# Windowed attention and a mixture of experts in one kernel: scores of four steps in one batch, a shorter lead of attention

## What was changed

The scores of four steps are one batch every fourth step, over four groups of 32 rows and into four buffers. The transposes, the values and the items share these buffers: the transposes of the first step of four go through `a_psA`, those of the others through `a_psS0`, and the values through `a_psS1`. The values come 7 steps behind the scores and not 4. The experts begin 5 steps after attention and not 12. The items stand at other steps. The copy of x to the output is issued in the routing phase, and the first gathers of expert rows stand ahead of the loop. The last unit's sum into the output is at the last step.

```diff
@@ route_phase, sync
+            sp.dma_start(out.rearrange("b l d -> (b l) d"), x.rearrange("b l d -> (b l) d")).then_inc(m.base_in, 16)
             sp.dma_start(m.raw2[:, :, :], w2[0].rearrange("(c p) d -> p c d", p=P)[:, 0:RAW, :]).then_inc(late_in, 16)
@@ layer_phase
-    LEAD = 12
-    LAG_N, LAG_T, LAG_V, LAG_O, LAG_H, LAG_Y = 2, 3, 4, 5, 6, 2
+    LEAD = 5
+    LAG_N, LAG_T, LAG_V, LAG_O, LAG_H, LAG_Y = 2, 3, 7, 8, 9, 2
-    ITEM_AT = {0: ("x", 0), 3: ("x", 1), 4: ("q", 0), 5: ("k", 0), 6: ("o", 0), 7: ("o", 1), 8: ("q", 1), 11: ("k", 1),
-               12: ("v", 0), 13: ("v", 1)}
+    ITEM_AT = {1: ("q", 1, 0), 5: ("k", 1, 0), 6: ("v", 0, 0), 7: ("v", 1, 0), 9: ("o", 0, -1), 13: ("o", 1, -1),
+               8: ("x", 0, 1), 12: ("x", 1, 1), 14: ("q", 0, 1), 15: ("k", 0, 1)}
+    TAIL = {AT + 8: ("o", 0, UNITS - 1), AT + 9: ("o", 1, UNITS - 1)}
+    SUM_AT = {(u + 2) * STEPS + 2: u for u in range(UNITS - 1)}
+    SUM_AT[AT + 10] = UNITS - 1
-        psS = [ps("a_psS0"), ps("a_psS1")]
-        psP, psO, psA = ps("a_psP"), ps("a_psO"), ps("a_psA")
+        psS = [ps(f"a_psS{i}") for i in range(GRP)]
+        psA = ps("a_psA")
+        psP = [psA, psS[0], psS[0], psS[0]]
+        psO = psS[1]
@@ gpsimd
+            for j in range(UT):
+                gather(0, j)
-                if i == 5 and t % STEPS == 9 and 0 <= t // STEPS - 1 < UNITS:
-                    u = t // STEPS - 1
+                if t in SUM_AT:
+                    u = SUM_AT[t]
                     pool.wait_ge(item_free, n_of["o", 1, u] + 1)
                     if mm >= HC:
                         for j in range(UT):
                             pool.wait_ge(row_out[j], 16 * ((mm - LAG_Y) // HC))
@@ tensor
-            def item_product(item):
+            def item_product(item, t):
                 kind, j, u = item
                 if n_of[item]:
                     pe.wait_ge(item_free, n_of[item])
+                turns = min(t - LAG_T + (1 if t % GRP == 0 else 0), AT)
+                if turns > 0:
+                    pe.wait_ge(pT_done, turns)
             def scores(t):
...
                 if t:
                     pe.wait_ge(max_done, t * BLK)
+                    if t > LAG_T:
+                        pe.wait_ge(pT_done, t - LAG_T)
+                    if t >= LAG_O:
+                        pe.wait_ge(o_free, (t - LAG_O) // GRP + 1 if (t - LAG_O) % GRP == GRP - 1 else (t - LAG_O) // GRP)
                 for j in range(BLK):
                     blk = half * BLK + j
-                    for i in range(2):
-                        c = (s + i) % GRP
+                    for c in range(GRP):
                         rows = slice(32 * c, 32 * c + 32)
-                        ins = pe.matmul(psS[i][:, j * P:(j + 1) * P],
+                        ins = pe.matmul(psS[c][:, j * P:(j + 1) * P],
                                         qz[u % 2][rows, mt, blk, :, :].rearrange("p s t -> p (s t)"),
                                         kT[u % 2][rows, mt, blk * WIN:blk * WIN + 2 * WIN], start=True, stop=True)
-                        if j == BLK - 1:
-                            ins.then_inc(s_done, 1)
+                ins.then_inc(s_done, 1)
-            def turned(a):
+            def turned(t):
+                a = t - LAG_T
                 pe.wait_ge(norm_done, a + 1)
                 if a:
                     pe.wait_ge(pT_done, a)
+                if t % GRP == 0:
+                    if items_before(t):
+                        pe.wait_ge(item_free, items_before(t))
+                else:
+                    pe.wait_ge(max_done, min(t, AT) * BLK)
                 for j in range(BLK):
-                    ins = pe.transpose(psP[:, j * P:(j + 1) * P], pr[:, a % PR, j, :], m.eye[:, :])
+                    ins = pe.transpose(psP[t % GRP][:, j * P:(j + 1) * P], pr[:, a % PR, j, :], m.eye[:, :])
                 ins.then_inc(t_done, 1)
@@ tensor, the loop
-                if t % 2 == 0 and t < AT:
+                if t % GRP == 0 and t < AT:
                     scores(t)
```

More of the change, by code:

```diff
@@ L312, in _, with route_phase @@
             pe.transpose(psB[:, 0:E * HC], raw_b1[:, :], m.eye[0:E * HC, 0:E * HC]).then_inc(b1_t, 1)
-def route_phase(nc, m, xn_dram, w2):
+def route_phase(nc, m, x, xn_dram, w2, out):
     C = K * NT
@@ L565, in _, with layer_phase @@
                                           ALU.mult, ALU.add))
-def layer_phase(nc, m, x, xn_dram, w1, w2, b2, out):
+def layer_phase(nc, m, xn_dram, w1, w2, b2, out):
     UT = L // 2 // P
@@ L634, in layer_phase @@
         o_even, o_free, o_high, o_low = (sem(f"a_o_{n}") for n in ("even", "free", "high", "low"))
-        base_in, sum_out = sem("a_base_in"), sem("a_sum_out")
+        base_in, sum_out = m.base_in, sem("a_sum_out")
         flat = out.rearrange("b l d -> (b l) d")
@@ L649, in item_at @@
                     return "t", k, (mm + back) // HC
+            if t in TAIL:
+                return TAIL[t]
             u, s = t // STEPS, t % STEPS
-            if s not in ITEM_AT:
+            if s not in ITEM_AT or t >= AT:
                 return None
-            kind, j = ITEM_AT[s]
-            u = u - 1 if kind == "o" else u + 1
-            return (kind, j, u) if 0 <= u < UNITS else None
+            kind, j, near = ITEM_AT[s]
+            u += near
+            return (kind, j, u) if (0 if kind == "o" else 1) <= u < UNITS else None
         order = [item_at(t) for t in range(LAST + 1)]
         n_of = {item: n for n, item in enumerate(i for i in order if i)}
+        items_before = lambda t: sum(1 for i in order[:t] if i)
         x_of = {item: n for n, item in enumerate(i for i in order if i and i[0] == "x")}
+        sums_before = lambda t: sum(1 for at in SUM_AT if at < t)
         last_chunk = lambda mm: mm % HC == HC - 1
@@ L706, in _ @@
                 load_b2(e)
-            sp.dma_start(flat, x.rearrange("b l d -> (b l) d")).then_inc(base_in, 16)
             for t in range(LAST + 1):
                 mm, u, s = t - LEAD, t // STEPS, t % STEPS
-                if s == 0 and u + 1 < UNITS:
+                if s == 5 and u + 1 < UNITS:
                     if u:
                         sp.wait_ge(item_free, n_of["k", 1, u] + 1)
-                        sp.wait_ge(s_done, u * STEPS)
+                        sp.wait_ge(s_done, u * (STEPS // GRP))
                     sp.dma_start(kT[(u + 1) % 2][:, :, 0:WIN], kT[u % 2][:, :, UL:UL + WIN]).then_inc(halo_in, 16)
-                if s == 4 and u + 2 < UNITS:
+                if s == 12 and u + 2 < UNITS:
                     sp.wait_ge(item_done, n_of["x", 1, u + 1] + 1)
                     sp.dma_start(xnr[:, :, :], xnv[:, (u + 2) * UT:(u + 3) * UT, :]).then_inc(xn_in, 16)
-                if s == 15 and u + 1 < UNITS:
-                    sp.wait_ge(item_free, n_of["v", 1, u + 1] + 1)
-                    new, old = (u + 1) % 2, u % 2
+                if s == 8 and 0 < u < UNITS:
+                    sp.wait_ge(item_free, n_of["v", 1, u] + 1)
+                    new, old = u % 2, (u - 1) % 2
                     sp.dma_start(vs[new][0:WIN, 0:1, :], va[old][WIN:P, UT - 1:UT, :]).then_inc(shift_in, 16)
@@ L760, in gather_old @@
                         pool.wait_ge(row_out[i], 16 * H)
-                if H:
-                    pool.wait_ge(sum_out, 16 * ((H + 1) // 2))
+                if sums_before(LEAD + H * HC + 6):
+                    pool.wait_ge(sum_out, 16 * sums_before(LEAD + H * HC + 6))
                 pool.indirect_dma_start(ys[:, j, :], None, flat,
@@ L782, in _ @@
                 H, i = mm // HC + 1, mm % HC
-                if 0 <= H < HALVES and i < 2:
+                if 0 < H < HALVES and i < 2:
                     for j in (2 * i, 2 * i + 1):
@@ L821, in _ @@
                     ins.then_inc(exp_done, 1)
+                G = group_at(t, LAG_O)
+                if G is not None:
+                    act.wait_ge(pv_done, G + 1)
+                    if G >= 2:
+                        act.wait_ge(o_low, G - 1)
+                    act.activation(of[:, G % 2, :, :], group_out[:, :, 0, :], ACT.Copy, scale=parity[:, 0:1]).then_inc(o_even, 1)
                 item = order[t - 1] if t else None
@@ L852, in _ @@
                     act.activation(hh[:, mm % HR, :], psF[:, :], ACT.Relu, bias=bias).then_inc(hh_done, 1)
[L853 to L858, removed]
                 G = group_at(t, LAG_H)
@@ L861, in _ @@
                     act.wait_ge(o_free, G + 1)
-                    if G >= STEPS // GRP and G % (STEPS // GRP) == 0:
-                        act.wait_ge(item_done, n_of["o", 1, G // (STEPS // GRP) - 1] + 1)
+                    if G >= STEPS // GRP and G % (STEPS // GRP) < 2:
+                        act.wait_ge(item_done, n_of["o", G % (STEPS // GRP), G // (STEPS // GRP) - 1] + 1)
                     act.activation(o_cols(oTh, G), of[:, G % 2, :, :], ACT.Copy).then_inc(o_high, 1)
@@ L909, in _ @@
                             .then_inc(item_free, 1)
+                G = group_at(t, LAG_O)
```

(47 more changed lines are left out.)

## The computation

```python
xn = _layernorm(x)                                # x: 4 x 1024 x 256
x = x + attn(xn, w_qkv, w_out) + ffn(xn, wg, w1, b1, w2, b2)

def attn(x, w_qkv, w_out):                        # 16 heads of 16, windows of 64
    qkv = (x @ w_qkv).reshape(B, L, 3, 16, 16)
    ...
    scores = jnp.einsum('bhnqd,bhnkd->bhnqk', qb, k_kv) * scale   # own and previous window
    attn = jax.nn.softmax(jnp.where(_band_mask(nb), scores, -1e30))
    ob = jnp.einsum('bhnqk,bhnkd->bhnqd', attn, v_kv)
    ...
    return out @ w_out

def ffn(x, wg, w1, b1, w2, b2):                   # top 2 of 8 experts, capacity 1024
    ...
    h = jax.nn.relu(jnp.einsum('ecm,mh->ech', disp, w1) + b1[:, None, :])   # 256 -> 1024
    y = jnp.einsum('ech,ehm->ecm', h, w2) + b2[:, None, :]                  # 1024 -> 256
    return jnp.sum(gate[..., None] * y[topi, pos_c], axis=1)
```

## Baseline

| | |
|---|---|
| time, median of 3 runs | 742.15 us (740.62 to 743.34) |
| profiled execution | 742.92 us, span 741.1 us |
| TensorE matmul / weight load busy | 93% / 80% |
| VectorE / ScalarE / GpSimd busy | 70% / 66% / 67% |
| chain that ended last | TensorE 75%, GpSimd 5%, issue 4%, DMA 3% |
| scores, first and last start | 67.5 us, 672.8 us |

### Profiler output for the unedited kernel

One profiled execution on the slowest core, in us unless ns is written; L12 is line 12 of the kernel. 1 busy time (PEld: TensorE's weight loads), 2 busy tenths in 40 slices (PEclk: granted clock), 3 DMA queues, 4 the chain that ended last, 5 costly groups with the idle time before them and its releaser, 6 DMA issues.

```text
span 741.1 us, 17527 instructions
## 1 busy us (share of the span) xinstructions
PE 687.9 (93%) x5816; PEld 591.2 (80%) x5817; DVE 519.6 (70%) x1949; ACT 486.1 (66%) x1570; POOL 498.1 (67%) x835
## 2 busy tenths in 40 slices
PE   5655889999999999999999999999999999999984
PEld 3344668888888888888888888888888888887873
DVE  7984676676878677766877687867776777678432
ACT  4654777767677667766776777676776677586421
POOL 4543766857877577767685777757777777678324
PEclk7987699999999999999999999999999999999998
DMA  9825712314422323233331433333322432142021
GB/s 308 262 43 139 247 41 66 96 52 93 117 82 89 80 81 113 81 68 105 104 96 58 93 105 87 88 75 86 110 60 59 104 111 67 59 93 67 29 58 59
DMA packets 60331, 70.97 MB, mean 96 GB/s; under 512 B 12323, under 2 KB 52516, under 8 KB 60176
## 3 DMA queue, kind: packets, MB, share of 16 engines
q1 hardware_dynamic: 46448, 39.99, 18.2%
q0 software_dynamic: 13440, 29.81, 15.6%
q10 hardware_dynamic: 352, 0.04, 0.0%
HBM read 48.28 MB, written 21.23 MB: 94 GB/s over the span
## 4 chain that ended last, share of the span: by engine, by line
PE 75%; POOL 5%; issue 4%; DMA 3%; DVE 1%; ACT 1%; POOLq 0%; DVEq 0%; ACTq 0%; SPq 0%
PE m_psF L50 21%; PE a_psA L50 10%; PE a_psS L1033 9%; PE a_psP L1044 8%; PE m_psY L988 8%; PE m_psY L989 7%; PE m_psY L990 7%; PE a_psO L1060 4%; PE a_psA L1004 3%; POOL a_p L779 2%; DMA out<-a_res 2%; POOL out L769 1%; POOL m_y L763 1%; DMA a_xnr<-xn_scratch 1%; DVE m_y L960 0%
## 5 line engine op out<-in xcount | busy, mean ns | idle before, releaser
L779 POOL TENSOR_SCALAR a_p<-a_p,a_rsum 128x128 f32<-128x128 f32 x512 | 235.4, 501 | 86.3 <-DVE a_rsum L924 85.5
L819 ACT ACTIVATE a_p<-a_p,a_nmax 128x128 f32<-128x128 f32 x512 | 199.5, 396 | 26.5 <-DVE a_nmax L917 26.4
L849 ACT ACTIVATE m_hf<-m_psF,b1T 128x512 f32<-128x512 f32 x128 | 88.0, 688 | 147.9 <-PE m_psF L50 145.5
L917 DVE CUSTOM_DVE_ANT_0 a_p<-a_psS,mask 128x128 f32<-128x128 f32 x512 | 117.5, 284 | 74.5 <-PE a_psS L1033 74.4
L988 PE MATMUL m_psY<-m_w2h,m_hh 128*128 128x256 f32 x512 | 154.7, 302 | 4.7 <-DVE m_y L881 4.7
L989 PE MATMUL m_psY<-m_w2l,m_hh 128*128 128x256 f32 x512 | 144.7, 283 | 0.0
L990 PE MATMUL m_psY<-m_w2h,m_hl 128*128 128x256 f32 x512 | 144.2, 282 | 0.0
L988 PEld LDWEIGHTS m_psY<-m_w2h,m_hh 128*128 128x128 f32 x512 | 96.9, 189 | 11.8 <-issue 11.5
L50 PE MATMUL m_psF<-m_xh,w1h 128*128 128x512 f32 x256 | 105.2, 411 | 0.0
L930 DVE COPY a_pT<-a_psP 128x512 f32<-128x512 f32 x128 | 85.4, 667 | 26.6 <-PE a_psP L1044 26.5
L769 POOL DMA_INDIRECT out<-m_y,row_of x64 | 64.5, 1007 | 58.7 <-DVE m_y L881 46.0
(11 more groups left out here) (187 smaller groups left out, 1307.1 us busy)
## 6 DMA issues: line engine op xcount, KB each, us to landing
raw<-in_L_ffn_w SPq DMA_DIRECT2D x60, 128.0 KB, 2.4
m_raw<-in_L_ffn_w SPq DMA_DIRECT2D x56, 128.0 KB, 2.4
n_xin<-in_L_attn_x SPq DMA_DIRECT2D x8, 512.0 KB, 7.6
xn_scratch<-n_xn SPq DMA_DIRECT2D x8, 512.0 KB, 7.9
out<-a_res POOLq DMA_DIRECT2D x8, 512.0 KB, 5.9
a_xnr<-xn_scratch SPq DMA_DIRECT2D x7, 512.0 KB, 3.7
raw<-in_L_ffn_w SPq DMA_DIRECT2D x1, 1024.0 KB, 10.9
vs<-va SPq DMA_DIRECT2D x4, 256.0 KB, 4.3
```

Of the source, the lines that this page charges most:

```text
L779: ins = pool.tensor_scalar(e, e, rsum[:, a % PR, j:j + 1], 0.0, ALU.mult, ALU.add)
L819: ins = act.activation(e, e, ACT.Exp, scale=-1.0, bias=nmax[:, a % PR, j:j + 1], accum_out=sums[:, a % PR, j:j + 1])
L849: act.activation(hf[:, mm % 2, :], psF[:, :], ACT.Relu, bias=bias)
L917: dve.tensor_tensor_reduce(out=pr[:, a % PR, j, :], in0=psS[a % 2][:, j * P:(j + 1) * P], in1=m.mask[:, band, :], scale=-(DH ** -0.5), sca ...
```

## Timing with the edit

Change in run time: -6.2%.

| | before | changed | |
|---|---|---|---|
| median | 741.64 us (740.62 to 743.34, 4 runs) | 694.96 us (694.7 to 696.3, 4 runs) | ratio 0.9376, 95% interval 0.9354 to 0.9398 |
| profiled execution / span | 742.92 / 741.1 us | 696.3 / 694.5 us | |

The kernel is 46.7 us (6.3%) faster.

A forecast was written before the change was run, and what follows sets the result against it. TensorE was taken to set the pace between about 120 and 670 us. The sum: 742 - 35 (batches) - 6.5 (lead) + 7.5 (tail) + 4 (buffer waits) = 712 us, range 701 to 738.

The forecast's parts named there:

- 35 saved by the batches: Scores on TensorE: a batch of four steps costs about 1.09 us instead of 2.18, so 32 batches save 35 us.
- seven joint steps in the place of seven with experts alone: LEAD 5: seven attention-only (2.9 us) and seven expert-only steps (3.03 us) become seven joint ones of 5.0 us, some 6.5 us less.
- the price of a step with experts alone: Steps after attention has ended: 3.03 us each, used in the sum for the short lead.
- the rival in the same text: Score loads are one 54 ns stream, four groups take 2.18 us, shared buffers cost 19 us: 757 us; chance of slower 0.06.
- waits for the shared buffers: TensorE waits for VectorE's copy of the same step, as probabilities, items and values share buffers with scores: 4 us allowed.
- The tail: End of the kernel: the last output sum, 5.88 us with an issue, follows the last scatter, about 7.5 us more.
- a batch of four costs what a batch of two did: Scores on TensorE: loads of four row groups overlap as those of two do, about 1.09 us a batch instead of 2.18.
- The sum for the lead and the tail: Short lead and kernel end together: 6.5 us gained by the lead, 7.5 us lost at the end.

## Looking back

### Why the prediction was wrong in size

The kernel went from 741.6 to 695.0 us, 46.7 us less where 30 were forecast. The main cause is the scores in batches of four: they bring 39.6 us (695.0 beside the 734.5 us of the kernel with batches of two that has the short lead and the early copy of x too). The short lead together with the early copy brings the other 7.1 us (741.6 to 734.5 with batches of two).

Nearly all of the miss lies between the first and the last product of the experts. By the prediction's terms this stretch was to be 17.2 us shorter (35 saved by the batches, against 13.8 for seven joint steps in the place of seven with experts alone, and 4 for waits). It was 31.8 us shorter. Two terms failed there in size, and a third did not occur.

- **Failed: the price of a step with experts alone.** The prediction took 3.03 us for it, from two starts at the very end of the kernel before, and so charged 7 x (5.0 - 3.03) = 13.8 us for the steps that the short lead makes joint ones. But in the kernel before the last 12 first products start at 680.8 to 724.1 us, 3.9 us apart on average: the last steps of attention still put transposes and values into these steps, and TensorE waits 2.3 us for VectorE in one of them. Seven steps at 5.0 - 3.9 us are about 7.7 us, and 8.3 were measured: from 616.2 to 624.5 us when the lead went from 12 to 5 with batches of two and the early copy. Error: 5.5 us. Transposes, values and the wait in the trace of the kernel before:

```profile
690.34 0.44 PE a_psP L1044 x4
...
694.03 1.01 PE a_psO L1060 x32
...
PE m_psY L988 <- DVE m_y L881: 2.3, 1, 2.3
```

- **Too small: what a batch saves beside its own time.** The prediction counted 35 us. The transposes right behind a batch take 0.59 us and others 0.44 us, and 32 batches fewer save another 0.15 us each, 4.8 us. The trace of the kernel before has these pieces, and the sum left them out, although the rival in the same text put about 5 us on the halved number of batches. Together 39.8 us are 0.31 us a step; the pace fell from 5.04 to 4.74 us. That the whole time agrees too (39.6 us) is partly luck: beside the same kernel with batches of two, the stretch of the experts is 36.9 us shorter and the lead-in before it 4.9, but the end is 3.9 us longer. The Trainium skill (TensorEngine Tiling (Array Packing), section Key Properties) says that a change of tiling mode drains TensorE; the 0.15 us behind each batch fit that, but no run here isolates the drain.
- **Did not occur: waits for the shared buffers.** The prediction allowed 4 us for transposes, values and items that share four buffers with the scores. Between 130 and 640 us TensorE has no idle time in the changed kernel. The waits that were added to the program end before TensorE comes to them.
- **The tail: nearly right in the end, partly by luck.** 7.5 us were forecast for the last sum behind the last scatter, and the stretch from the last expert product to the end grew by 8.7 us (17.0 to 25.7). But the lead, for which they were forecast, brought only 3.9 of them with batches of two (17.9 to 21.8). Another 3.9 came with the batches of four (21.8 to 25.7), whose values come three steps later: the last output projection, at half clock, then holds up the sum as well. With it two steps earlier, the sum's issue follows the scatter's landing after 0.49 us instead of 2.70, and the kernel took 693.8 us, a difference inside the noise.
- **Right: a batch of four costs what a batch of two did.** The prediction held that the loads of four row groups overlap as those of two do, 1.09 us a batch; it is 1.10 us. With the groups taken in pairs inside the same batch it is 1.65 us and the kernel takes 713.0 us; one after the other it is 2.75 us and the kernel takes 747.7 us. The rival, a single stream of loads 54 ns apart, is refuted: in the changed kernel the loads of four groups start 6 to 7 ns apart. The trace of the kernel before had spoken against it already: its sixteen loads come in pairs, 7 ns apart, one pair each 108 to 112 ns, and 54 ns is only the average.
- **Missing from the prediction, though not an error of its sum: the copy of x.** The sum for the lead and the tail, 1 us lost, supposes that nothing new stands in the way of the first expert rows. That nearly holds in the changed kernel, but only because the copy was moved. With the copy's old place and a short lead, the first gathers meet it on the DMA engines: with the changed kernel's copy alone put back, a gather lands after 10.9 us instead of 4.4, TensorE waits 18.1 us for the rows instead of 5.6, and the kernel takes 707.9 us. So the copy's place is worth 12.9 us with batches of four and 9.8 us with batches of two, and nothing with a long lead (741.5 us beside 741.6, and 712.1 beside 711.9). The kernel before with the short lead and the copy in its old place took 744.3 us, close to the 743 us of that sum, but by luck: a collision of 9.8 us that the sum did not have stands against 8.1 us that the lead was better than forecast.

The errors add up to the miss. Lead and tail: 7.1 us gained where 1 was to be lost, 8.1 us (5.5 for the price of the steps and 3.6 at the end, less 1.0 in the stretches before the experts). Batches: 39.6 for 35, 4.6 us. No waits: 4 us. Together 16.7 us, the distance between the forecast gain of 30 and the measured 46.7.

With a long lead the batches of four bring less, 29.6 us (712.1 beside 741.6). Most of these 10 us can be accounted for by the pace of the joint steps, those with attention and experts, as an estimate. With the long lead a joint step goes from 5.04 to 4.74 us and there are some 115 of them, 34 us; with LEAD 5 it goes from 5.08 (batches of two and the early copy, starts 162.1 to 568.3 us) to 4.74 us and there are 123, 41 us. Why batches of two take 0.04 us more a step with LEAD 5 was not looked into. In the attention-only stretch the cheaper batch gains nothing, as TensorE there waits for GpSimd and VectorE, 6.1 and 4.7 us. In that run its granted clock also stayed low, 0.50 from 80 to 94 us and 0.62 from 94 to 108, where the kernel before had 0.79 and 1.00; what that costs was not tested by itself. The two long leads also differ by a step (12 and 13).

### What to carry to other kernels

When a change lets a stage start earlier, look at what the DMA engines do at its new start, not at its old one: a copy that was free behind a long lead cost some 10 to 13 us beside a short one. Take the price of a step from the steps that the change touches, on average, and not from two starts at the quietest end: 3.03 us was 3.9. In these runs small matmuls on row groups cost by the longest row group, not by their number, so interleave as many groups as there are; and count the batches too, as the transposes behind each are slower. Where a diff moves a transfer with no comment, give it a term of its own, together with the change that needs it: neither of the two shows its worth alone. And where a run agrees with a sum, see whether the sum has the same terms: 744.3 us beside 743 hid two of 8 to 10 us.

### What the runs showed of the hardware

- Four row groups of 32 x 128 float32 scores run side by side at 112 ns a matmul in each, 6 to 7 ns apart: 32 instructions in 1.10 us, where 16 on two groups took 1.09 us.
- Written one group after the other, they still overlap: the next group starts 554 ns behind, when by its spacing the group ahead has three of eight matmuls still to start. Thirty-two then take 2.75 us; strictly one after another they would take over 3.5.
- A copy of 4 MB (4096 rows of 256 float32) between two places in memory, on one queue for 18 us, delays gathers of another queue: four of them take 10.9 us to landing (median) instead of 4.4.
